# Query stage of an attention and routed-expert layer: reciprocal, product and residual add over two tiles at once

**Profiler page.** How to read it: one execution, slowest core, us unless ns; L and a number is a source line. 1 busy time by engine, 2 the same in 40 slices (tenths; PEclk the granted TensorE clock), 3 DMA queues, 4 the chain that set the end, 5 groups by cost and what they waited for, 6 DMA issues and landing times.

```text
span 263.0 us, 5687 instructions
## 1 busy us (share of the span) xinstructions
PE 210.5 (80%) x1207; PEld 172.4 (66%) x1208; DVE 159.2 (61%) x681; ACT 138.8 (53%) x379; POOL 79.0 (30%) x130
## 2 busy tenths in 40 slices
PE   6889999999988979898997986818897759978000
PEld 2689898898877879686887865702685537855000
DVE  0587878777647888568686677170273735737500
ACT  1073746566643857555765665400475846938700
POOL 6000000000000005160633336541035756666670
PEclk9999999999999999799998899555999997999855
DMA  5954434625394204041321012135744536552210
GB/s 147 376 167 151 117 126 128 191 80 159 105 377 160 78 5 132 32 141 48 136 100 62 31 54 82 62 134 162 195 148 124 155 117 192 157 146 97 72 36 0
DMA packets 23582, 32.76 MB, mean 125 GB/s; under 512 B 3309, under 2 KB 17262, under 8 KB 23440
## 3 DMA queue, kind: packets, MB, share of 16 engines
q1 hardware_dynamic: 19200, 23.26, 28.5%
q0 software_dynamic: 3504, 8.66, 9.1%
q10 hardware_dynamic: 864, 0.67, 0.9%
HBM read 22.85 MB, written 10.78 MB: 128 GB/s over the span
## 4 chain that ended last, share of the span: by engine, by line
PE 34%; issue 23%; DVE 12%; SPq 12%; ACT 6%; DMA 4%; another core or an unknown queue 2%; POOL 2%; DVEq 1%; POOLq 1%; ACTq 0%
PE bank L915 6%; PE bank L887 6%; SPq L350 5%; SPq L343 4%; PE bank L902 4%; PE bank L991 4%; PE bank L961 2%; PE bank L1055 2%; ACT e_sb L478 2%; PE bank L974 2%; PE bank L865 2%; DMA w_raw<-in_WfkT 2%; ACT x L526 2%; POOL out L448 2%
## 5 line engine op out<-in xcount | busy, mean ns | idle before, releaser
L421 POOL DMA_INDIRECT routed_rows<-x,row_of x32 | 31.4, 983 | 131.1 <-DVE row_of L787 112.2
L448 POOL DMA_INDIRECT out<-o_sb,out_row x40 | 38.9, 973 | 28.7 <-issue 13.9
L1055 PE MATMUL bank<-w_sb,xsT 128*128 x160 | 43.7, 398 | 1.4 <-issue 0.7
L835 DVE TENSOR_TENSOR y<-bank,bias_sb 128x256 f32<-128x256 f32 x40 | 16.8, 420 | 31.2 <-PE bank L1055 26.9
L887 PE MATMUL bank<-wqc,xT_sb 128*128 128x256 f32 x128 | 34.7, 396 | 0.0
L902 PE MATMUL bank<-wkc,xTs 128*128 128x256 f32 x192 | 32.2, 304 | 2.0 <-DVE xTs L620 1.3
L915 PE MATMUL bank<-xr,e_sb 128*128 128x257 f32 x128 | 32.9, 384 | 0.7 <-issue 0.7
L1055 PEld LDWEIGHTS bank<-w_sb,xsT 128*128 128x128 f32 x160 | 28.2, 196 | 6.9 <-issue 4.5
L553 ACT COPY xsT<-bank 128x256 f32<-128x256 f32 x40 | 14.8, 371 | 31.4 <-PE bank L1047 26.8
L902 PEld LDWEIGHTS bank<-wkc,xTs 128*128 128x128 f32 x192 | 26.1, 189 | 4.4 <-DVE xTs L620 2.3
L478 ACT ACTIVATE e_sb<-neg_s,neg_max 128x256 f32<-128x256 f32 x32 | 16.3, 509 | 22.5 <-DVE neg_max L609 22.1
(11 more groups left out here) (121 smaller groups left out, 346.8 us busy)
## 6 DMA issues: line engine op xcount, KB each, us to landing
xT_sb<-in_xT SPq DMA_DIRECT2D x16, 512.0 KB
xs<-routed_rows SPq DMA_DIRECT2D x40, 132.0 KB
x_sb<-in_x SPq DMA_DIRECT2D x8, 512.0 KB, 3.5
w_sb<-in_W SPq DMA_DIRECT2D x2, 1024.0 KB, 8.5
bias_sb<-in_b SPq DMA_DIRECT2D x1, 1024.0 KB, 11.5
out<-o_sb,out_row POOLq DMA_INDIRECT x40
routed_rows<-filler ACTq DMA_DIRECT2D x4, 132.0 KB
routed_rows<-filler SPq DMA_DIRECT2D x4, 132.0 KB
```

Source lines behind the costliest of these rows:

```text
L421: pool.indirect_dma_start(out=rows, out_offset=bass.IndirectOffsetOnAxis(ap=row_of[:, group, i:i + 1], axis=0), in_=x1[:, slot, :], in_off ...
L448: pool.indirect_dma_start(out=out, out_offset=bass.IndirectOffsetOnAxis(ap=out_row[:, slot:slot + 1], axis=0), in_=o_sb[:, slot, :], in_of ...
L835: dve.tensor_tensor(y[:, t.slot, :], f_ps[t.slot % RING], bias_sb[:, expert_columns(packed_experts, step)], ALU.add).then_inc(f_biased, 1)
L1055: last = pe.matmul(f_ps[r], xsT[:, r, c, :], w_sb[:, c, expert_columns(packed_experts, step)], start=(c == 0), stop=(c == 1))
```

**Starting point.**

| what | value |
|---|---|
| measured time, median of 3 runs | 254.73 us (253.44 to 255.71) |
| span of the profiled execution (no time without the profiler is given for it alone) | 263.0 us |
| PE, VectorE (DVE), ScalarE (ACT) busy over the span | 80%, 61%, 53% |
| 80 to 100 us, key tiles and first queries: PE, DVE, ACT busy | 17.31, 17.83, 12.01 us |
| 120 to 140 us, queries alone: PE, DVE, ACT busy | 18.84, 15.18, 13.86 us |
| 120 to 140 us, granted PE clock | 1.00 |
| reciprocal, 128x16, from 95 to 180 us | 253 ns mean, 25 recorded |
| product and residual add, 128x256 each, same stretch | 422 and 420 ns mean |

**Computes.**

```python
q = softmax((x @ Wq.T + bq) @ Wfq.T + bfq)      # over all 256 values
k = softmax((x @ Wk.T + bk) @ Wfk.T + bfk)
v = x @ Wv.T + bv                               # q, k, v split in 16 heads of 16
scores = q @ k.T; probs = scores / scores.sum(-1)
x = layernorm(x + probs @ v)                    # linear attention: no exp on the scores
idx = argmax(x @ sign(tile_sigs).T)             # one of 8 experts for each token
x = layernorm(x + x @ W[idx] + b[idx])
```

**Patch.** PSUM banks 3 and 4 are declared as one tensor, so that one VectorE instruction can read both. PE multiplies the contexts of two tiles in its even steps and none in its odd steps; VectorE takes reciprocal, product and add for both tiles in its odd steps, and both tiles' statistics in its even steps. The `eT` buffer goes from two tiles to four. The semaphores of these steps count pairs.

```diff
-        eT_sb = sb("eT_sb", [P, 2, 2, P])
+        eT_sb = sb("eT_sb", [P, GROUP, 2, P])
...
+        pair_banks = ctx.enter_context(nc.psum_tensor("pair_banks", [P, 2, 512], F32))
+        bank = low + [pair_banks[:, i, :] for i in range(2)] + high
+        ctx_pair = pair_banks[:, :, 0:2 * KVW].rearrange("p t (c e) -> p t c e", c=2)
... ScalarE
-                    wait_tiles(act, ctx_ready, t, -1)
-                    act.copy(eT_sb[:, par], eT_ps).then_inc(eT_saved, 1)
+                    wait_groups(act, ctx_ready, t, -1, size=2)
+                    act.copy(eT_sb[:, t.slot % GROUP], eT_ps).then_inc(eT_saved, 1)
... VectorE
-                mid = tile_at(turn, BATCHES, step, 2)
-                back = tile_at(turn, BATCHES, step, 3)
+                pair_at = tile_at(turn, BATCHES, step, 3) if step % 2 == 1 else None
...
-                if back is not None:
-                    wait_tiles(dve, y_ready, back, 1)
-                    dve.bn_stats(stats[:, back.slot, :], y[:, back.slot, :]).then_inc(stats_ready, 1)
+                for lag in (4, 3) if step % 2 == 0 else ():
+                    t = tile_at(turn, BATCHES, step, lag)
+                    if t is not None:
+                        wait_groups(dve, y_ready, t, 1, size=2)
+                        dve.bn_stats(stats[:, t.slot, :], y[:, t.slot, :]).then_inc(stats_ready, 1)
...
-                if mid is not None:
-                    par = mid.slot % 2
-                    wait_tiles(dve, ctx_ready, mid, 1)
-                    dve.reciprocal(rden[:, par], ctx_ps[par][:, :, P:KVW]).then_inc(rden_ready, 1)
+                if pair_at is not None:
+                    wait_groups(dve, ctx_ready, pair_at, 1, size=2)
+                    dve.reciprocal(rden[:, :], ctx_pair[:, :, :, P:KVW]).then_inc(rden_ready, 1)
...
+                if pair_at is not None:
+                    wait_groups(dve, rden_ready, pair_at, 1, size=2)
                     dve.tensor_tensor(
-                        ctxn[:, par, :].rearrange("p (h w) -> p h w", w=HW),
+                        ctxn[:, :, :].rearrange("p t (h w) -> p (t h) w", w=HW),
+                        ctx_pair[:, :, :, 0:P],
...
-                    dve.tensor_tensor(y[:, mid.slot, :], ctxn[:, mid.slot % 2, :],
-                                      one(x_sb[:, bass.ds(mid.n, 1), :]), ALU.add).then_inc(y_ready, 1)
+                    dve.tensor_tensor(y[:, pair_at.slot:pair_at.slot + 2, :], ctxn[:, :, :],
+                                      x_sb[:, bass.ds(pair_at.n, 2), :], ALU.add).then_inc(y_ready, 1)
... PE
-                t = tile_at(turn, BATCHES, step, 3)
-                if t is not None:
+                for lag in (4, 3) if step % 2 == 0 else ():
+                    t = tile_at(turn, BATCHES, step, lag)
+                    if t is None:
+                        continue
                     wait_tiles(pe, eT_saved, t, 1)
-                    wait_tiles(pe, ctxn_ready, t, -1)
+                    wait_groups(pe, ctxn_ready, t, 0, size=2)
...
-                    last.then_inc(ctx_ready, 1)
+                    if par == 1:
+                        last.then_inc(ctx_ready, 1)
```

More of the change, by code:

```diff
@@ L214, in build @@
         assert X ** BODY <= 1 << 24
-        bank = [ctx.enter_context(nc.psum_tensor(f"bank{i}", [P, 512], F32)) for i in range(8)]
+        low = [ctx.enter_context(nc.psum_tensor(f"bank{i}", [P, 512], F32)) for i in range(3)]
+        pair_banks = ctx.enter_context(nc.psum_tensor("pair_banks", [P, 2, 512], F32))
+        high = [ctx.enter_context(nc.psum_tensor(f"bank{i}", [P, 512], F32)) for i in range(5, 8)]
+        bank = low + [pair_banks[:, i, :] for i in range(2)] + high
         fold_ps, fold_row_ps = bank[2][:, :], bank[6][:, 0:E]
@@ L506, in queries @@
                 if t is not None:
-                    par = t.slot % 2
                     wait_tiles(act, eT_ready, t, 1)
-                    wait_tiles(act, ctx_ready, t, -1)
-                    act.copy(eT_sb[:, par], eT_ps).then_inc(eT_saved, 1)
+                    wait_groups(act, ctx_ready, t, -1, size=2)
+                    act.copy(eT_sb[:, t.slot % GROUP], eT_ps).then_inc(eT_saved, 1)
                 t = tile_at(turn, BATCHES, step, 0)
@@ L718, in queries @@
                 next(small, None)
-                if mid is not None:
-                    par = mid.slot % 2
-                    wait_tiles(dve, rden_ready, mid, 1)
+                if pair_at is not None:
+                    wait_groups(dve, rden_ready, pair_at, 1, size=2)
                     dve.tensor_tensor(
-                        ctxn[:, par, :].rearrange("p (h w) -> p h w", w=HW),
-                        ctx_ps[par][:, :, 0:P].rearrange("p c (h w) -> p c h w", w=HW),
-                        rden[:, par].rearrange("p c h -> p (c h)")[:, :, None].to_broadcast([P, HEADS, HW]),
+                        ctxn[:, :, :].rearrange("p t (h w) -> p (t h) w", w=HW),
+                        ctx_pair[:, :, :, 0:P],
+                        rden[:, :].rearrange("p t c h -> p (t c h)")[:, :, None].to_broadcast([P, 2 * HEADS, HW]),
                         ALU.mult).then_inc(ctxn_ready, 1)
@@ L742, in queries @@
                 next(small, None)
-                if mid is not None:
-                    wait_tiles(dve, ctxn_ready, mid, 1)
-                    wait_tiles(dve, x1_ready, mid, -5)
-                    dve.tensor_tensor(y[:, mid.slot, :], ctxn[:, mid.slot % 2, :],
-                                      one(x_sb[:, bass.ds(mid.n, 1), :]), ALU.add).then_inc(y_ready, 1)
+                if pair_at is not None:
+                    wait_groups(dve, ctxn_ready, pair_at, 1, size=2)
+                    wait_tiles(dve, x1_ready, pair_at, -5)
+                    dve.tensor_tensor(y[:, pair_at.slot:pair_at.slot + 2, :], ctxn[:, :, :],
+                                      x_sb[:, bass.ds(pair_at.n, 2), :], ALU.add).then_inc(y_ready, 1)
                 next(small, None)
@@ L990, in queries @@
                     for h in range(2):
-                        last = pe.matmul(ctx_ps[par][:, h, :], eT_sb[:, par, h, :],
+                        last = pe.matmul(ctx_ps[par][:, h, :], eT_sb[:, t.slot % GROUP, h, :],
                                          one(kvd[:, bass.ds(t.turn, 1), h, :]), start=True, stop=True)
-                    last.then_inc(ctx_ready, 1)
+                    if par == 1:
+                        last.then_inc(ctx_ready, 1)
                 t = tile_at(turn, BATCHES, step, 2)
```

**Outcome.** New time over old: 1.031, so slower.

The changed kernel takes 261.08 us (median of 4 runs, 259.11 to 262.83), the kernel before 254.08 us (median of 4, 253.14 to 255.71). The ratio is 1.031, with a 95% interval of 1.020 to 1.042: slower by about 7 us. For the experiments the kernel before was timed again: 253.11 us beside the first four, 253.56 us beside the last three.

What follows compares the result with a forecast made beforehand. PE was taken to set the pace, 4.65 us for an undisturbed pair. A longer chain, 0.5 us for each of 12 pairs, plus 6 us, less 1.5 us given back, made plus 4.5 us: 259 us, range 253 to 264.5.

Steps and rivals of the forecast that it cites:

- The chain as it was laid out: Pair step from context matmuls through reciprocal, product, bias step, exp, normalizations, transposes and projection; next contexts at 5.3 to 5.5 us instead of 4.65.
- VectorE does not set the pace where the change acts: PE sets the pace there, 4.65 us for an undisturbed pair; the change takes 0.4 to 0.5 us a pair from VectorE.
- The bias step 0.83 us later: On VectorE, waiting for both tiles' contexts adds 0.56 us and multiplying twice the width some 0.27 us before the bias step.
- Normalizations ending 4.2 us after the contexts start: In the pair step, the two normalizations were to end 4.2 us after the context matmuls start, against 3.37 us before.
- Context steps 5.3 to 5.5 us apart: On PE, half a transpose pair (about 0.25 us) and a 0.86 us projection put the next context step there, instead of 4.65.
- The 1.5 us to be given back: Key tiles beside first query tiles, VectorE 17.8 of 20 us busy: four pairs give back 1 to 2 us, counted as 1.5.
- the 0.5 us for each pair: Cost of the longer pair-step chain, partly replacing existing stalls (routing steps, loop turn): 0.5 us for each of 12 pairs, plus 6 us.
- The way to the other side: Existing waits hide the longer chain, freed VectorE time shortens routing steps: 0.25 us over 16 pairs, 250.5 us; over 1% faster 0.13.

**Why the prediction was right, and where a size was off.**

**Main cause.** Doing two tiles at once makes VectorE's bias step with maximum, which stands behind reciprocal and product in program order, start 2.12 us after PE starts the contexts instead of 1.31 us. That step is on a loop that PE cannot outrun: contexts, reciprocal, product, bias step, exp, the two normalizations, their transposes, projection, next contexts. Two more of its links are program order alone: the normalizations do not read the result of the exp, but stand behind it on ScalarE, and the projection stands behind the transposes on PE. Every second pair also holds the ranking of tokens for the expert stage. In a pair without ranking the loop now takes 5.27 us, where the kernel before took 4.56 us with no gap on PE. Three runs show it. Putting off the bias step alone in the kernel before, by 0.65 us and with no pairing at all, cost 0.65 us in each pair without ranking and 5.0 us in all (258.60 against 253.56 us). Over nine pairs of the loop turns it cost 4.4 us, where the change, with a delay of 0.81 us, cost 5.9 us. Moving the bias step, and the small product for the normalizations behind it, ahead of reciprocal and product in the changed kernel brought these pairs to 4.37 us, but the time only to 258.74 us, as a second loop over GpSimd's token numbers took over (below). With that loop shortened as well, the changed kernel took 254.84 us, 1.007 of the kernel before where the change alone is at 1.031: most of the loss was back. The same shortening alone, with the bias step left where the change has it, gave 261.80 us, and the bias step first in the kernel before gave 253.91 us, 1.004 of it: the order counts only where the change has made the chain longer.

**What was forecast rightly.** The direction (slower, 0.67), and the range (253 to 264.5 us for 261.08 us). The chain as it was laid out:

- VectorE does not set the pace where the change acts: 0.46 us a pair less VectorE work, forecast as 0.4 to 0.5, bought nothing. The Trainium skill, page Perfetto Trace Analysis, section Optimizing Scalar/DVE Operations, says that grouping helps where the engine is saturated, and that breaking instructions up may let work finish sooner where it is not and yet makes others wait. On the first half the trace agrees: VectorE was busy for 16.55 of 20 us in the query stage before and for 15.46 after, and its saved time bought nothing while PE came to wait for it. Breaking up reciprocal and product alone, with PE's contexts still in pairs, gave 0.19 us of chain and no measurable time.
- The bias step 0.83 us later (0.56 for the second context, 0.27 for the wider product): 0.81 us measured in pairs without ranking, 2.12 less 1.31.
- Normalizations ending 4.2 us after the contexts start: 4.15 us (118.77 to 122.92).
- Context steps 5.3 to 5.5 us apart: 5.27 in pairs without ranking, just below, 5.56 to 5.85 in the others.

**The terms that were mis-sized.** The sum was plus 4.5 us, measured were plus 7.0 us. The 1.5 us to be given back while the key tiles still run failed outright, and the 0.5 us for each pair was too small: 0.66 us.

- Four pairs were to give back 1 to 2 us while the key tiles still run beside the first query tiles, as VectorE is nearly full there. Nothing came back. From the first query projection to the first scores the kernel before takes 18.25 us and the changed one 18.31 us (73.34 to 91.59 and 73.09 to 91.40), although VectorE's busy time from 80 to 100 us fell from 16.8 or 17.8 us in the two traces of before to 15.9 us. A nearly full engine was taken for the pace of the stage without a look at the chain in it. Nor was it full where the key tiles run: it was busy for 10.5 of the 14 us from 76 to 90 us, and 2.35 us of the 17.8 were two adds on the expert weights at 90.9 us, done once. The next two pairs, where the first turn ends, take 2.5 us longer together (6.98 and 6.20 against 6.05 and 4.63). About 1 us of that is not the work itself: behind a PE wait of 1.48 us the granted clock was 0.50 from 100 to 102 us, and the projection took 1.91 us. In the run with nothing but the earlier token numbers on top of the change, the same wait of 1.48 us was followed by a clock of 1.00, and the pair took 5.19 us instead of 6.20.
- The longer chain was counted with 0.5 us for each of 12 pairs, in place of the full 0.8, because stalls that are there already would hide some. The trace used for that had three waits of 1.8 to 2.1 us in the loop turns (VectorE at 106.65 and 118.95, ScalarE at 141.57) for something it does not name. A second trace of the same kernel, 250.7 us long, has no such waits, and pairs without ranking in it take 4.56 us, the others 4.63 to 5.53. Over nine pairs of the loop turns the loss is 5.9 us (49.0 less 43.1), so 0.66 us a pair: 0.71 in pairs without ranking, 0.6 in the others. There was less slack to hide in. That the total of this term, 6 us, came out is in part luck: fewer pairs lost more each. The span of the first trace, 263.0 us against timed runs of 253 to 256 us, was the warning.

**The way to the other side** (freed VectorE time shortens the routing steps, 250.5 us) did not come about: the time from the first routing operation on VectorE to the row numbers became longer, 3.0 to 3.9 us before and 3.8 to 4.5 us after the change. That the small operations now stand between wider ones would explain it, but no run tests it.

**The rivals.** The wide instructions over two PSUM banks are not what costs: with reciprocal and product tile by tile and PE still in pairs, the kernel took 260.67 us, and the wide product takes 0.69 us, like the add that reads no PSUM. GpSimd's row scatters do not set the pace either: with the first token numbers written about 0.9 us earlier and nothing else moved, the kernel took 261.80 us. PE's contexts in pairs do no harm by themselves, as they were still in pairs in the run of 254.84 us. The granted clock takes a share that no run separates: between 95 and 104 us, at the end of the first turn, it fell to about half in three of the five traces with contexts in pairs, and in none of the four traces of kernels that go tile by tile; a fall there goes with about 1 us. What the last 0.7% of the run of 254.84 us is stays open. Its trace still has token number waits of 1.1 to 1.2 us in the loop turns, and a granted clock of 0.56 to 0.58 from 96 to 100 us.

**What to carry to other kernels.**

Before two instructions are merged, look at what stands behind them in the same engine's program: merging delays everything there by the wait for the second input and by the added width, and if one of those later instructions is on a loop through the bottleneck engine, the delay comes back in every turn, here 0.65 us for 0.65 us in pairs without ranking and about 0.3 us in the others, though the merging engine is idle for about a fifth of the time. Put the instruction that others wait for first and merge what has slack. And when the profiled span is not close to the timed runs, take a second trace before counting on the stalls of the first.

**What was not expected.**

**A second loop lies close behind the first.** A group's scores lead to the row numbers on VectorE, then to four row scatters and the token numbers on GpSimd, and these to the normalizations that reuse the buffer, eight tiles later. In the kernel before, with its bias step early enough, normalizations already waited for it by 0.3 to 0.7 us in some turns. Moving the bias step forward in the changed kernel ran into it: waits of up to 1.6 us within the loop turns, and 258.74 us instead of the 251 to 255 us expected. Writing the first token numbers after three scatters instead of four then brought 3.9 us, about 2 us of it because the granted clock did not fall in one pair, and brought nothing where the first loop was still the longer one.

**One such wait can cost twice.** In the run with the bias step first PE idled for 1.15 us ahead of the transposes, and the granted clock fell from 1.00 to 0.52, from 2.4 to 1.2 GHz, for about 3 us; the projection took 1.92 us instead of 1.03. It does not happen each time: in the same run PE idled for 1.07 and 1.16 us at the same place two and four pairs later, and the clock stayed at 1.00.

**Width is cheap on VectorE, instructions are not free.** The add took 0.42 us for 128x256 and 0.69 us for 128x512, so about 0.15 us of duration is paid for each instruction (twice 0.42 less 0.69). By the starts, where neighbours overlap, it is 0.10 us: the bias step starts 0.35 us after a product of 128x256 and 0.60 us after one of 128x512. The Trainium skill, page VectorE: DVE Perf Modes, section "The TRN2 errata — SBUF-src ops pay a fixed extra latency per instruction", speaks of a fixed extra latency for each instruction that reads SBUF, whatever its size. The trace agrees in kind.
